# Weighted chain rows in two PSUM banks, and gelu written back into z's PSUM banks, in a two-layer graph network

## The edit

The weighted rows of the chain no longer go back into the gather ring: ScalarE writes them two by two into PSUM banks 1 and 3, VectorE reads them there, and the gather ring is released by ScalarE's reading instead of by VectorE's step. What used banks 1 and 3 in that stage moves to banks 0, 6 and 7, with the waits that this needs. The copies of the two turned weights, after row 3 before, now come before row 0. In the edge stage, gelu overwrites z in PSUM, VectorE reads it there for the logits, and TensorE waits for the logits instead of gelu before it reuses a pair of banks.

```diff
+            WJ = 2
+            def weighted_at(j):
+                return bank(1 + 2 * (j // WJ % 2))[:, j % WJ * D:(j % WJ + 1) * D]
...
@@ gpsimd, gathers of the chain
                     if q >= RINGG:
-                        eng.wait_ge(stepped, (q - RINGG + 1) * GJ)
+                        eng.wait_ge(gw_ready, (q - RINGG + 1) * GJ)
@@ scalar, weights of the chain
+                for n, w in enumerate((wsT, wn)):
+                    eng.wait_ge(wT_ps, n + 1)
+                    eng.activation(w[:, :], bank(n), ACT.Copy).then_inc(wT_ready, 1)
+                eng.wait_ge(wT_ready, 2)
                 for j in range(CH):
...
-                    eng.activation(row_at(j), row_at(j), ACT.Copy, scale=chain_w[:, j:j + 1]).then_inc(gw_ready, 1)
+                    if j % WJ == 0 and j >= 2 * WJ:
+                        eng.wait_ge(stepped, j - WJ)
+                    eng.activation(weighted_at(j), row_at(j), ACT.Copy, scale=chain_w[:, j:j + 1]).then_inc(gw_ready, 1)
@@ vector, step of the chain
-                    eng.wait_ge(gw_ready, j + 1)
+                    eng.wait_ge(gw_ready, min(CH, j // WJ * WJ + WJ))
                     eng.scalar_tensor_tensor(out=state_at(j), in0=state_at(j - 1) if j else first_state[:, :],
-                                             scalar=smask[:, j:j + 1], in1=row_at(j), op0=ALU.add, op1=ALU.max).then_inc(stepped, 1)
+                                             scalar=smask[:, j:j + 1], in1=weighted_at(j), op0=ALU.add, op1=ALU.max).then_inc(stepped, 1)
@@ tensor, edge_step
-                        wait(eng, gelu_ready, (g - 1) * 2)
+                        wait(eng, logit_ready, g - 1)
...
                     if p is not None:
-                        eng.wait_ge(gelu_ready, g * 2)
+                        eng.wait_ge(logit_ready, g)
@@ scalar, edge_step
-                            eng.activation(gath3(r)[:, 2 * half:2 * half + 2, 0:D],
-                                           bank(2 * (g % 2) + half).rearrange("p (k d) -> p k d", k=2), ACT.Gelu)\
-                               .then_inc(gelu_ready, 1)
+                            zb = bank(2 * (g % 2) + half)
+                            eng.activation(zb, zb, ACT.Gelu).then_inc(gelu_ready, 1)
@@ vector, edge_step
-                            zk = gath3(r)[:, k, 0:D]
-                            ins = eng.tensor_tensor_reduce(zk, zk, w2b[:, :], 1.0, 0.0, ALU.mult, ALU.add, logit[r % 3][:, k:k + 1])
+                            zk = bank(2 * (g % 2), 2)[:, k * D:(k + 1) * D]
+                            ins = eng.tensor_tensor_reduce(gath3(r)[:, k, 0:D], zk, w2b[:, :], 1.0, 0.0, ALU.mult, ALU.add, logit[r % 3][:, k:k + 1])
```

More of the change, by code:

```diff
@@ L560, in gnn_two_layers @@
             tps = sem2("tps")
+            rows_taken = sem2("rows_taken")
             tv = sem2("tv")
@@ L782, in window_starts @@
                     eng.wait_ge(cnt_ready, NT)
-                    eng.matmul(bank(3)[0:NGR, 0:NT + 1], ones[0:ER, 0:NGR], cnt[:, :], start=True, stop=True).then_inc(starts_ready, 1)
+                    eng.matmul(bank(0)[0:NGR, P:P + NT + 1], ones[0:ER, 0:NGR], cnt[:, :], start=True, stop=True).then_inc(starts_ready, 1)
                 def product(b, w, v, k_of):
@@ L798, in task_second @@
                     eng.wait_ge(x_added, NG)
+                    eng.wait_ge(rows_taken, 1)
                     eng.wait_ge(vec_taken, 1)
@@ L805, in turn_weights @@
                     eng.wait_ge(params_in, 32)
+                    eng.wait_ge(x_added, NG)
                     for k in range(2):
-                        ins = eng.transpose(bank(3)[:, k * TY:(k + 1) * TY], emb[:, k * P:(k + 1) * P], ident[0:TY, 0:TY])
+                        ins = eng.transpose(bank(6)[:, k * TY:(k + 1) * TY], emb[:, k * P:(k + 1) * P], ident[0:TY, 0:TY])
                     for jh in range(2):
                         for ih in range(2):
-                            ins = eng.transpose(bank(1)[:, jh * D + ih * P:jh * D + ih * P + P],
+                            ins = eng.transpose(bank(7)[:, jh * D + ih * P:jh * D + ih * P + P],
                                                 msgw[:, ih * D + jh * P:ih * D + jh * P + P], ident[:, :])
@@ L817, in type_rows @@
                     for k in range(2):
-                        eng.matmul(bank(3)[0:TY, 0:D], embT[:, k * TY:(k + 1) * TY], attw[:, (4 + k) * D:(5 + k) * D], start=k == 0, stop=False)
+                        eng.matmul(bank(6)[0:TY, 0:D], embT[:, k * TY:(k + 1) * TY], attw[:, (4 + k) * D:(5 + k) * D], start=k == 0, stop=False)
                     for k in range(2):
-                        ins = eng.matmul(bank(3)[0:TY, 0:D], taskB[:, k * TY:(k + 1) * TY], attw[:, (6 + k) * D:(7 + k) * D],
+                        ins = eng.matmul(bank(6)[0:TY, 0:D], taskB[:, k * TY:(k + 1) * TY], attw[:, (6 + k) * D:(7 + k) * D],
                                          start=False, stop=k == 1)
@@ L880, in _ @@
                 eng.matmul(bank(0)[0:WIN, 0:NT], tri[:, :], cnt_n[:, :], start=True, stop=True)
-                eng.matmul(bank(1)[0:WIN, 0:NT], ones[0:WIN, 0:WIN], cnt_n[:, :], start=True, stop=True)
-                ins = eng.matmul(bank(3)[0:WIN, 0:NT], tied_b[:, :], tied_n[:, :], start=True, stop=True)
+                eng.matmul(bank(0)[0:WIN, NT:2 * NT], ones[0:WIN, 0:WIN], cnt_n[:, :], start=True, stop=True)
+                ins = eng.matmul(bank(0)[0:WIN, 2 * NT:3 * NT], tied_b[:, :], tied_n[:, :], start=True, stop=True)
                 ins.then_inc(ends_in, 1)
@@ L992, in slots @@
                         eng.wait_ge(starts_ready, 1)
-                        after(eng.tensor_copy(s_f[:, :], bank(3)[0:NGR, 0:NT + 1]))
+                        after(eng.tensor_copy(s_f[:, :], bank(0)[0:NGR, P:P + NT + 1]))
                         after(eng.tensor_copy(s_i[:, :], s_f[:, :]))
@@ L1027, in batch @@
                     n, r = in_batch(q), q % RINGB
+                    if q == 0:
+                        eng.wait_ge(starts_ready, 1)
                     if q >= RINGB:
@@ L1041, in weights @@
                             eng.tensor_copy(taskB[:, k * TY:(k + 1) * TY], task[:, k:k + 1].to_broadcast([P, TY]))
-                        eng.tensor_copy(msgwT, bank(1))
-                        eng.tensor_copy(embT, bank(3)[:, 0:2 * TY]).then_inc(tv, 2)
+                        eng.tensor_copy(msgwT, bank(7))
+                        eng.tensor_copy(embT, bank(6)[:, 0:2 * TY]).then_inc(tv, 2)
                     if part == 1:
@@ L1059, in weights @@
                         eng.wait_ge(tps, 2)
-                        after(eng.tensor_tensor(rsb, bank(3)[0:TY, 0:D], ab1, ALU.add))
+                        eng.tensor_tensor(rsb, bank(6)[0:TY, 0:D], ab1, ALU.add).then_inc(rows_taken, 1)
+                        eng.wait_ge(rows_taken, 1)
                         after(eng.tensor_copy(rpart[:, 0:D], rsb))
@@ L1092, in ends @@
                         eng.wait_ge(ends_in, 1)
-                        tie_n = bank(3)[0:WIN, 0:NT]
+                        tie_n = bank(0)[0:WIN, 2 * NT:3 * NT]
                         after(eng.tensor_scalar(end_0[:, :], tie_n, 0.0, None, ALU.is_gt))
                         eng.tensor_scalar(keep, end_0[:, 0:GN], -1.0, NEG, ALU.add, ALU.mult)
-                        after(eng.tensor_copy(end_t[:, :], bank(1)[0:WIN, 0:NT]))
+                        after(eng.tensor_copy(end_t[:, :], bank(0)[0:WIN, NT:2 * NT]))
                         after(eng.tensor_tensor_scan(end_f[:, :], end_t[:, :], zeros_n[:, :], 0.0, ALU.add, ALU.add))
@@ L1106, in ends @@
                         late = slice(GN, NT)
-                        after(eng.scalar_tensor_tensor(out=end_t[:, late], in0=bank(3)[0:WIN, late], scalar=float(P * CH),
+                        after(eng.scalar_tensor_tensor(out=end_t[:, late], in0=bank(0)[0:WIN, 2 * NT + GN:3 * NT], scalar=float(P * CH),
                                                        in1=end_f[:, late], op0=ALU.add, op1=ALU.subtract))
@@ L1530, in _ @@
                 over_groups(edge_step, RING, 2)
-                eng.wait_ge(gelu_ready, (NGR - 1) * 2)
+                eng.wait_ge(logit_ready, NGR - 1)
                 keep_warm(8, 2 * ((NGR - 2) % 2))
```

## The program it belongs to

```python
# layer 0: a maximum over the incoming edges
h = relu(feat @ W_pool.T + b_pool)
m = h[src] * weight                                  # one weight per edge
neigh = segment_max(m, dst, num_segments=n)          # 0 where a node has no edge
x = x + feat @ W_self.T + b_self + neigh @ W_neigh.T + b_neigh
...
# layer 1: a weighted sum over the incoming edges
att_in = concatenate([x_src, x_dst, e, task_rep])
edge_delta = tanh(gelu(att_in @ att_W1 + att_b1) @ att_W2 + att_b2)   # the logit
edge_weight = 1.0 + edge_scale * edge_delta
messages = messages * edge_weight
agg = segment_sum(messages, dst) / maximum(segment_sum(edge_weight, dst), 1.0)
```

## Where the time went without the edit

| | |
|---|---|
| time, median of 3 runs | 1526.24 us (1522.98 to 1614.54) |
| the profiled execution | 1517.52 us, span 1515.7 us |
| TensorE matmul busy | 987.0 us, 65% |
| VectorE busy | 917.7 us, 61% |
| GpSimd busy | 872.1 us, 58% |
| ScalarE busy | 604.9 us, 40% |

### Profiler output for the unedited kernel

The page is one execution under the profiler, slowest core; times in us unless marked ns, Lnnn a source line. Parts: engine busy times, 40 slices in busy tenths (PEclk is TensorE's granted clock), DMA queues, the critical chain, the costliest instruction groups (busy, mean ns, idle before and its releaser), DMA issues. The chain is left out here.

```text
span 1515.7 us, 18843 instructions
## 1 busy us (share of the span) xinstructions
PE 987.0 (65%) x5080; PEld 733.7 (48%) x5080; DVE 917.7 (61%) x2634; ACT 604.9 (40%) x1494; POOL 872.1 (58%) x886
## 2 busy tenths in 40 slices
PE   7332244525304331588959889888988888888985
PEld 6211123313203220567746666566666666666674
DVE  5358255725827335345637667676776767767748
ACT  6333141414232342123225445445454445455444
POOL 0467747666775676562165666566666666666202
PEclk9655555555555555789989999999999999999998
DMA  5548537545855456434675666666766666666232
GB/s 149 136 146 304 172 123 225 195 143 181 306 175 185 153 197 216 133 101 129 157 207 149 198 189 196 182 195 195 199 195 195 195 197 194 196 191 194 83 93 78
DMA packets 105544, 267.09 MB, mean 176 GB/s; under 512 B 25133, under 2 KB 46100, under 8 KB 99300
## 3 DMA queue, kind: packets, MB, share of 16 engines
q0 software_dynamic: 54608, 166.75, 38.2%
q1 hardware_dynamic: 49044, 97.39, 19.7%
q10 hardware_dynamic: 1792, 1.75, 0.4%
HBM read 195.73 MB, written 68.95 MB: 175 GB/s over the span
## 5 line engine op out<-in xcount | busy, mean ns | idle before, releaser
L690 POOL DMA_INDIRECT gath<-hp_d,chain_src x391 | 386.5, 989 | 228.1 <-issue 160.8
L1383 POOL DMA_INDIRECT gbuf<-pm_d,srcs x357 | 349.7, 980 | 200.2 <-issue 89.7
L726 ACT ACTIVATE gath<-gath,chain_w 128x256 f32<-128x256 f32 x391 | 165.6, 497 | 274.1 <-DMA gath<-hp_d,chain_src 213.1
L934 DVE SCALAR_TENSOR_TENSOR hist<-hist,smask,gath 128x256 f32<-128x256 f32 x390 | 189.0, 485 | 125.7 <-issue 57.5
L1504 PE MATMUL ps<-qw,halves 128*128 x1275 | 216.4, 277 | 26.4 <-issue 13.5
L1752 DVE TENSOR_TENSOR acc<-ps,acc 112x272 f32 x425 | 186.8, 440 | 75.1 <-DVE acc L1752 30.8
L1506 PE MATMUL ps<-gbuf,ident 128*128 128x256 f32 x714 | 218.0, 386 | 4.3 <-issue 4.1
L1528 PE MATMUL ps<-gbuf,placed 128*112 128x272 f32 x714 | 187.1, 398 | 48.8 <-ACT placed L1613 20.1
L1592 ACT ACTIVATE gbuf<-ps 128x512 f32<-128x512 f32 x180 | 102.1, 592 | 289.0 <-PE ps L1506 171.6
L1765 DVE CUSTOM_DVE_ANT_0 gbuf<-gbuf,w2b 128x256 f32<-128x256 f32 x357 | 131.6, 420 | 116.0 <-ACT gbuf L1592 64.6
L1504 PEld LDWEIGHTS ps<-qw,halves 128*128 128x128 bf16 x1275 | 125.0, 99 | 117.2 <-issue 59.1
(11 more groups left out here) (302 smaller groups left out, 1423.0 us busy)
## 6 DMA issues: line engine op xcount, KB each, us to landing
hist_d<-hist SPq DMA_DIRECT2D x48, 1024.0 KB
gath<-hp_d,chain_src POOLq DMA_INDIRECT x391
wn<-node_row_d SPq DMA_DIRECT2D x27, 224.0 KB
key<-node_row_d SPq DMA_DIRECT2D x26, 224.0 KB
gbuf<-pm_d,srcs POOLq DMA_INDIRECT x357
pm_d<-gbuf SPq DMA_DIRECT2D x6, 896.0 KB, 5.3
hb_d<-gbuf SPq DMA_DIRECT2D x7, 448.0 KB, 3.5
qw<-hb_d SPq DMA_DIRECT2D x7, 448.0 KB, 8.1
```

Of the source, the lines that this page charges most:

```text
L690: eng.indirect_dma_start(row_at(j), None, hp_d[:, :], bass.IndirectOffsetOnAxis(ap=chain_src[:, j:j + 1], axis=0)).then_inc(got[q % RINGG] ...
L726: eng.activation(row_at(j), row_at(j), ACT.Copy, scale=chain_w[:, j:j + 1]).then_inc(gw_ready, 1)
L934: eng.scalar_tensor_tensor(out=state_at(j), in0=state_at(j - 1) if j else first_state[:, :], scalar=smask[:, j:j + 1], in1=row_at(j), op0= ...
L1383: eng.indirect_dma_start(gath3(g % RING)[:, k, 0:2 * D], None, pm_d[:, :], bass.IndirectOffsetOnAxis(ap=srcs[:, g * SG + k:g * SG + k + 1] ...
```

## Measured

The kernel now needs 1.2% more time.

The kernel after the change takes 1538.4 us (median of 10 runs, 1525.02 to 1555.14) against 1518.11 us before on the same chip (10 runs, 1508.42 to 1614.54). The ratio is 1.0121, with a 95% interval of 1.0077 to 1.0166: slower by 1.2%, some 18 us. That is within 2%, but it is outside the predicted range and on the other side of the predicted direction.

A forecast was written before the change was run, and what follows sets the result against it. The prediction took GpSimd's 391 gathers, with their stalls for VectorE to free buffers, to set the chain's length. Chain gain 24 us, edge zero: 1526 - 24 = 1502 us, 8 times in 10 between 1480 and 1527.

The forecast's parts named there:

- The early release of the gather buffers: Chain: a ring buffer goes once ScalarE has read it; GpSimd gains 5.0 us per stall, at most 40, counted 24.
- eight stalls: Chain: GpSimd's waits of 4.6 to 10.5 us for VectorE to free a ring buffer, holding 53 us.
- some of the stalls would grow: Chain: with less time for VectorE to catch up, stalls lengthen; one reason for counting 24 of at most 40 us.
- Each operation's cost: Chain: gather issued every 1.24 us, step 0.485, weighting 0.497 a row; edge: logit 0.420, perhaps tens of ns different.
- The coupling: Chain: ScalarE at most four rows ahead could stop VectorE catching up, 0.1 us more per step over 391 steps.
- the strongest way to the other side: Coupling plus z banks held longer, 0.1 us in 107 groups: near 1576 or 1545 us; slower by over 2%: 0.07.
- The edge stage counts zero: Edge: z matmul waits for logits some 2 us later, still before TensorE wants the banks; no gain or loss.
- The starting value: Whole kernel: 1526 us before the change, from which the forecast gain of 24 us was taken.

## Looking back

### Why the prediction was wrong

The prediction was 1502 us, a gain of 24 from 1526; the measured median is 1538.4 against 1518.11 before, a ratio of 1.0121 [1.0077, 1.0166], a loss of about 18.

**The main cause of the outcome is that the weighted rows of the chain pass through PSUM.** With five gather buffers, and these released only by VectorE's step, two kernels that differ only in the memory of the four weighted rows took 1549.7 us (PSUM, 1.0114 [1.0074, 1.0154] of the kernel before) and 1533.39 us (SBUF, 1.0019 [0.9978, 1.0059]). With six buffers, the chain part with the same late release took 1528.14 us with rows in PSUM and 1513.72 us with rows in place. Twice, PSUM costs 14 to 16 us. The prediction had no term for the memory of the rows: it put it at nothing, without a reason.

Term by term:

- *The early release of the gather buffers gives GpSimd 5.0 us of credit in each of eight stalls, and 24 us of that count as gain.* This is the step that failed. The credit is there: at GpSimd's long stalls its lead over VectorE is 23 to 29 rows after the change and 21 to 25 before. But it pays nothing that shows. GpSimd's stalls of over 1.5 us behind the first gather sum to 61.8 us before (11 of them) and 82.9 us after (11 again). The whole chain part took 1.0077 of before's time, and 1.0039 with the release by VectorE's step put back, a difference inside the intervals. GpSimd's gathers do not set the stage's length alone; VectorE, which waits for other engines' signals, does as well. From 60 us to the last step of the chain it idled 270.0 us before and 290.8 after, about as much more as the stage grew. Adding up the stalls of the engine that waits counted the symptom. The prediction said that some of the stalls would grow, but took 16 of 40 us for it, where they grew by 21. The early release was timed only with rows in PSUM; what it would give with the weighted rows in a ring of their own in SBUF is not measured.
- *Each operation's cost.* The prediction took the chain's operations as unchanged. They became shorter: gathers 989 to 951 ns, weighting 497 to 468, step 485 to 479. Over 391 gathers that is 14.8 us less work for GpSimd, and the stage still became 18.8 us longer in the traces: GpSimd's idle time rose by 21.9 us, and the last step came 16.7 us after the last gather instead of 4.8.
- *The coupling, which lets ScalarE be only four rows ahead, could stop VectorE from catching up*, the strongest way to the other side. It was the right direction by the wrong mechanism. The coupling alone, rows in place, took 0.9963 [0.9933, 0.9994] of before; with the pairs, the moved banks and the moved waits too, 0.9965 [0.9945, 0.9984]. A slip of the sum stands there as well: 0.1 us on 391 steps and on 107 groups is 49.8 us, which gives 1576 with nothing gained, but 1564 with half of the 24 us, and not 1545.
- *The edge stage counts zero.* The edge part alone took 1526.57 us, 1.0046 [1.0005, 1.0088], some 7 us. The new waits on the logits alone took 0.9987 [0.9946, 1.0027], so for them the zero stands, and the logit operation is unchanged (420 and 419 ns). What the zero left out shows in the trace with gelu in z's banks: a gelu that waits 7.0 us falls time and again on the evacuation that comes every seventh group, and the z matmul behind it waits about 3 us. The z matmul's waits of over 1.5 us are 13 in the trace after, 48.8 us in all, where the kernel before has 4 with 21.8. That gelu's place is the cause is what the traces say (666.7 us of edge stage with it, 650.4 with the waits alone, 649 to 660 in all traces with the old edge code); it is not shown, as the timed intervals of the two overlap.
- The two parts make up the whole: 1.0077 x 1.0046 = 1.0123, measured 1.0121. The starting value, 1526 us from three runs, was 8 us above the later median of ten, 1518.11.

**What stays open.** Why rows in PSUM make the stage longer, when each operation is shorter, was not settled. What goes with it in each such trace is that TensorE's signal reaches VectorE late. The last of three small matmuls near the end of the chain ended at 583.4 us after the change, and VectorE's first read of them ran at 605.84, after 9.32 us of waiting. In the five traces with rows in PSUM the signal that this read waits for came 20 to 24 us after the recorded end of the matmul, also where VectorE read so late that it did not wait. Of the six traces with rows in SBUF two have the signal, 0.02 us (the kernel before) and 6.7 us after the matmul, and in all six the read ran without a wait 4 to 16 us after it. Moving the read 20 steps down took the wait in front of it away and won no time (1.0062 [1.0034, 1.0091], against 1.0039 [1.0006, 1.0071] unmoved), so this wait is not the cause by itself. Nor is the loss in one place: with six buffers and the late release, step 350 of the chain started at 577.3 us with rows in PSUM and at 570.9 with rows in place, and the last 40 steps took 59.2 and 51.6 us. Single traces of the chain stage also vary: 568 to 580 us with rows in SBUF, 581 to 591 with rows in PSUM. Why gelu in PSUM makes the late gelu fall on the same group so often is open as well.

The step of the chain read two SBUF operands before and reads one now, and the long gathers went: 78 to 90 gathers over 1000 ns in each trace with rows in SBUF, 2 to 8 with rows in PSUM. In the kernel before, gathers that overlap a step took 1022 ns and the others 950. The Trainium skill, "SBUF — State Buffer", section "Who interferes with whom", states that a VectorE instruction with two SBUF inputs contends with a GpSimd instruction that reads SBUF, over the pair of ports that the two engines share under an exclusive lock. The gather reads its row numbers from SBUF. The traces agree in direction and in which gathers are long; that the lock is the reason, no run here shows by itself. The shorter gathers are worth 14.8 us of GpSimd's time; the measured 1.0077 of the chain part says that GpSimd's busy time was not what the stage waited for.

### What to carry to other kernels

Before counting an engine's stalls as time to be won, find what the engine it waits for is itself waiting for: here VectorE was held by the signals of others, and 5 us of credit for the gathers in each stall came to none. A row-by-row saving in busy time (38 ns a gather, 29 a weighting, 6 a step) is no prediction of a stage's time while the waits around it can grow by more. Where a change moves both the memory and the waits, build one kernel with each, and pair kernels that differ in the memory alone on the same chip. A stage's length from one trace varies (568 to 580 us here for chains with rows in SBUF), so a cost is taken from timed runs and a trace tells where to look.

### What the runs showed of the hardware that was not expected

- ScalarE's operations are shorter into PSUM: 497 to 468 ns for 128x256 out of SBUF, 592 to 577 ns for the gelu of 128x512 out of PSUM. The Trainium skill, "PSUM — Partial Sum Buffer", section "Specifications (TRN2)", calls ScalarE's writes "faster to PSUM than to SBUF"; these traces agree, with 29 and 15 ns.
- A gather issued by GpSimd is longer where it overlaps a VectorE step with two SBUF operands: 1022 ns against 950, at most 2040; with one of the operands in PSUM both are 950 to 952, at most 1319.
- A result of TensorE can be used long after its recorded end: 583.4 us to 605.84 us here, with VectorE idle for the last 9.32 us. The kernel before has such a delay too: at 333.16 us VectorE made a batch of one-hot matrices after 16.42 us of waiting for TensorE, whose last matmul of that kind had ended at 313.7.
- In the edge stage a stretch of 5 us with TensorE busy for 2.48 us was followed by 5 us at a mean granted clock of 0.66, between 5 us at 1.00 before and at 1.00 after it. In the kernel with the new waits alone TensorE was busy for 4.56 of the first 5 us, and the clock stayed at 1.00.
